# RWKV attention block: the order of key and value channels in the products, and where r by channel comes from

## The chip, the cores and the metric

The kernel runs on one core of a Trainium2 chip. Its engines work side by side: TensorE (PE; its weight loads are PEld) multiplies matrices into PSUM banks, VectorE (DVE) and ScalarE (ACT) work on SBUF and PSUM, GpSimd (POOL) on SBUF alone, SyncE (SP) starts transfers. They wait for each other by semaphores. The metric is the time of one execution in microseconds.

## The reference

Input x is 8 sequences of 1024 tokens with 128 channels. Two blocks follow one another, each as x + layernorm(block(layernorm(x))): an RWKV attention, and a mixture of experts (a shared expert and 8 routed ones, 2 per token). The change touches the attention only. What it computes, with 16 heads of N = 8 channels, and w and u given per head:

```python
xx = jnp.pad(x, ((0, 0), (1, 0), (0, 0)))[:, :Tv] - x        # the token before, minus this one
xk = x + xx * time_maa_k                                     # also xv, xr, xg
r = (xr @ Wr.T)...; k = (xk @ Wk.T)...; v = (xv @ Wv.T)...   # per head
g = gelu(xg @ Wg.T)
def step(state, inp):                                        # over chunks of tokens
    rc, kc, vc = inp
    att = rc @ kc
    yc = att * Wmat @ vc + rc @ state * wb                   # Wmat: powers of w by distance, u on the diagonal
    new_state = ws * state + kc * wk @ vc
    return (new_state, yc)
yn = (y - mean) / jnp.sqrt(var + EPS) * ln_w + ln_b          # per head
out = yn * g @ Wo.T
```

## The kernel before

**Tiles and stages.** The tokens are cut into 16 tiles of 512: a tile holds 128 consecutive tokens (the partitions) of 4 sequences (q = 0 to 3). A first stage runs the attention tile by tile and leaves y of all tiles in SBUF (`yres`). A second stage does the norm, the output projection, the shared expert and the routing; a third runs 71 blocks of routed tokens through the experts; a last one sums and writes. Every engine has its own queue, written out by hand; an engine starts an instruction when the one before it has been issued and its semaphore waits (`wait_ge`) hold.

**One attention tile t.** A chunk is 128 tokens here. Within it y of a head is the sum over n of r[n] times D(k[n] v[m]), where D is a 128x128 matrix of decay powers over tokens. So for each pair of heads hp (8 per tile):

- GpSimd forms z = k[n] v[m] for all n and m (`a_z`, L482): 128 x 512 values, 2 heads x 4 sequences x 8 n x 8 m;
- TensorE multiplies by the decay matrices of the two heads (`a_D`), into one of three banks;
- VectorE multiplies by r[n] (`a_P`, L853) into `pp`;
- after two pairs VectorE sums over n (`a_y`, L861), 1024 values to 128.

The order inside z, the bank and `pp` is (g, n, m), with m innermost, g being head and sequence. `a_P` repeats each r[n] over the 8 values of m; `a_y` reads n as its innermost dimension, so with a step of 8 words.

**The part between chunks.** From tile 2 on, y also gets r times the state. For this TensorE needs r by channel (channels on partitions, tokens along the row). `a_rT` computes it as a projection of its own: six passes of 128x512 in 16-bit floats (hi and lo parts of x and of the weights), into bank 5 (`bkA`). VectorE scales it by a table of decay powers (`a_rTd`, L845), TensorE multiplies it with the state S (`a_YI`) into bank 7 (`bkS`), VectorE adds it to y (`a_yi`, L886). The state itself: GpSimd scales k (`a_kdec`, L494), TensorE multiplies with v (`a_U`, bank 7), VectorE masks (`a_um`, L872; `a_YI` waits for it, since both use bank 7) and adds (`a_S`, L879).

**The input side, ahead by one or two tiles.** VectorE takes statistics (`a_stats`, L824 and L829), GpSimd the reciprocal root (`a_rstd`, L452 to L464), ScalarE normalizes (`a_xn`, L610 to L618), TensorE transposes into bank 5 (`a_xT`, L1299), ScalarE and VectorE split the result into hi and lo (`a_xh`, L604; `a_xl`, L835). TensorE projects k, v and r with tokens on partitions (`a_proj`, six passes of 128x384 for each q) into banks 3 and 4 (`bkK`); ScalarE moves each result to `kvr`, by head (`a_kvr`, L635). g is projected by channel (`a_gT`), and ScalarE applies its function (`a_g`, L641).

**Order.** TensorE's queue for tile t: `a_rT(t)`, then the eight `a_D`, between them the four `a_proj(t+1, q)`, `a_U` after the second, `a_YI` after the fourth, `a_xT(t+2)` after the sixth, `a_gT(t+1)` after the seventh. VectorE's: statistics of t+2, `a_rTd`, then two products and a reduce four times, with `a_um` after the first reduce, `a_S` after the third, `a_xl(t+2)` between the last two products, and `a_yi` last. GpSimd's: the eight `a_z`, with `a_kdec` after the second, `a_rstd(t+2)` after the third and a small copy (`a_edge`) after the fourth. All of TensorE's matmuls go through a helper, so the profile shows them as L1290; `a_xT` is L1299.

Of the kernel before, what the change touches and what calls it, by code (L numbers as in the profile page):

```python
# [8 lines left out]
ALU = mybir.AluOpType  # L9
ACT = mybir.ActivationFunctionType  # L10
AX = mybir.AxisListType
# [55 lines left out]
def build(nc, x, maa_k, maa_v, maa_r, maa_g, decay, faaaa, wr, wk, wv, wg, wo, ln_w, ln_b,  # L67
          wfc_s, bfc_s, wproj_s, bproj_s, w_router, wfc, bfc, wproj, bproj, out):
    ctx = ExitStack()
    with ctx:  # L70
# [45 lines left out]

        WORK = 16100
        work = sb("work", [P, WORK])
        cut_at = [0]

        def cut(n, dt=F32, of=None):
# [20 lines left out]
        w128 = cut(1)  # L142
        hmask = cut(C)
        rTd = cut(TOK)
        kdec = cut(TOK)
# [82 lines left out]
            "a_stats a_mv a_ve a_rstd a_nm a_xc a_xn a_xT a_xh a_edge a_xl a_p a_kvr a_gT a_g "  # L228
            "a_rT a_rTd a_z a_D a_P a_y a_kdec a_U a_um a_S a_YI a_yi "
            "r_set r_const bp_in bp_hi bp_lo "  # L230
# [194 lines left out]
        def _(pool):  # L425
# [41 lines left out]
            def a_edge(t):  # L467

                pool.wait_ge(s["a_p"], Q * (t - 1))
                pool.wait_ge(s["a_gT"], t - 1)  # L470
                pool.wait_ge(s["a_xl"], t - 1)
                if t >= 4:
                    pool.wait_ge(s["a_rT"], t - 3)
                pool.tensor_copy(xT4[t % 2][:, :, :, 0], xT4[t % 2][:, :, :, P]).then_inc(s["a_edge"], 1)

            def a_z(t, hp):
                n = H // 2 * t + hp
                if hp == 0:
                    pool.wait_ge(s["a_kvr"], Q * (t + 1))
                if n >= ZB:  # L480
                    pool.wait_ge(s["a_D"], n - ZB + 1)
                pool.tensor_tensor(  # L482
                    z[n % ZB].rearrange("p (g n m) -> p g n m", n=N, m=N),
                    pair_of(of_head(t, KK), hp).rearrange("p (g n) -> p g n", n=N).unsqueeze(3).to_broadcast([P, 2 * Q, N, N]),
                    pair_of(of_head(t, VV), hp).rearrange("p (g m) -> p g m", m=N).unsqueeze(2).to_broadcast([P, 2 * Q, N, N]),
                    ALU.mult).then_inc(s["a_z"], 1)
# [115 lines left out]
        def _(act):  # L602
# [24 lines left out]
            def a_kvr(t, q):  # L627
                act.wait_ge(s["a_p"], Q * t + q + 1)
                if t >= 2 and q == 0:

                    act.wait_ge(s["a_z"], H // 2 * (t - 1))
                    act.wait_ge(s["a_kdec"], t - 1)
                    act.wait_ge(s["a_U"], t - 1)
                    act.wait_ge(s["a_P"], H // 2 * (t - 1))
                act.activation(kvr[t % 2].rearrange("p (g q n) -> p g q n", q=Q, n=N)[:, :, q, :],  # L635
                               bkK[q % 2][:, 0:3 * C].rearrange("p (g n) -> p g n", n=N), ACT.Copy,
# [182 lines left out]
        def _(dve):  # L819
# [18 lines left out]
            def a_rTd(t):  # L838

                dve.wait_ge(s["a_rT"], t - 1)  # L840
                if t == 2:
                    dve.wait_ge(s["dtab_done"], H + 3)
                else:
                    dve.wait_ge(s["a_YI"], t - 2)
# [3 lines left out]
            def a_P(t, hp):  # L848
                n = H // 2 * t + hp
                dve.wait_ge(s["a_D"], n + 1)  # L850
                if n >= 4:
                    dve.wait_ge(s["a_y"], (n - 4) // 2 + 1)
                dve.tensor_tensor(pp[n // 2 % 2][:, n % 2 * TOK:(n % 2 + 1) * TOK].rearrange("p (g m) -> p g m", m=N),  # L853
                                  bkD[n % ND][:, :].rearrange("p (g m) -> p g m", m=N),
                                  pair_of(of_head(t, RR), hp).unsqueeze(2).to_broadcast([P, 2 * Q * N, N]),
                                  ALU.mult).then_inc(s["a_P"], 1)

            def a_y(t, g):
                n = H // 4 * t + g
                dve.wait_ge(s["a_P"], 2 * n + 2)  # L860
                dve.tensor_reduce(tile_of(yres, t)[:, g * P:(g + 1) * P].rearrange("p (g m) -> p g m", m=N),  # L861
                                  pp[n % 2].rearrange("p (g n m) -> p g m n", n=N, m=N), AX.X, ALU.add)\
                   .then_inc(s["a_y"], 1)
# [51 lines left out]
            for n in range(4):  # L915
                dve.wait_ge(s["w_hi_done"], 2 * n + 2)
                for d in range(2):
# [10 lines left out]
                              ahead[:, :].unsqueeze(1).to_broadcast([P, H, P]), ALU.mult).then_inc(s["dtab_done"], 1)  # L928
            dve.tensor_scalar(rtab, rtab, FC_DESCALE, 0.0, ALU.mult, ALU.add).then_inc(s["dtab_done"], 1)
            dve.wait_ge(s["dtab_done"], 2)  # L930
# [357 lines left out]
        def _(pe):  # L1288
# [18 lines left out]
            def a_proj(t, q):  # L1307
# [5 lines left out]
                if n >= 2:  # L1313
                    pe.wait_ge(s["a_kvr"], n - 1)
                for d, at in ((0, slice(1, X1)), (1, slice(0, P))):
                    i = three(bkK[q % 2][:, 0:3 * C], xT4[t % 2][:, 0, q, at], xT4[t % 2][:, 1, q, at],
# [10 lines left out]

            def a_rT(t):
                pe.wait_ge(s["a_xl"], min(t + 2, TILES))
                for d, at in ((0, slice(1, X1)), (1, slice(0, P))):  # L1330
                    i = three(bkA[:, :].rearrange("p (q s) -> p q s", q=Q), wp4[:, d, 0, RR * C:(RR + 1) * C],
                              wp4[:, d, 1, RR * C:(RR + 1) * C], xT4[t % 2][:, 0, :, at], xT4[t % 2][:, 1, :, at],
                              d == 0, d == 1)
                i.then_inc(s["a_rT"], 1)

            def a_D(t, hp):
                n = H // 2 * t + hp
                pe.wait_ge(s["a_z"], n + 1)
                if n == 0:
                    pe.wait_ge(s["dtab_done"], H + 3)  # L1340
                    pe.wait_ge(s["late_ev"], 3)
# [280 lines left out]
```

## Time and profile before

| | us |
|---|---|
| median of 2 runs | 959.49 (959.31 to 959.67) |
| profiled execution | 957.15, span 955.4 |
| attention stage, to the last addition to y | about 0 to 315 |
| second stage | about 315 to 580 |
| blocks of routed tokens, then the last sum | about 580 to 955 |

In the span TensorE is busy for 712.1 us (75%), VectorE for 742.7 us (78%), ScalarE for 399.2 us (42%), GpSimd for 554.3 us (58%). From tile 2 to tile 13 the attention stage repeats every 18.62 us. Times of rows are in us from the start of the span; the mean of a group is in ns. TensorE's matmuls are pipelined, so a matmul's own duration (381 ns for 512 columns) is longer than the distance to the next one; the busy time of a group counts overlaps once. "issue" in the chain of waits is time in which an engine waited for nothing that the profile shows, which includes waits for a semaphore that came in time for another. The clock share is TensorE's granted clock: 1.00 is 2.4 GHz, 0.50 is 1.2 GHz.

### The profile page before, as it was taken

What the parts mean: (1) busy time and instruction counts of PE and PEld (TensorE: products, weight loads), DVE (VectorE), ACT (ScalarE), POOL (GpSimd) and SP (SyncE); (2) the same over time, 40 slices, a digit from 0 to 9 for tenths busy, and PEclk for the clock granted to TensorE, in tenths of its full rate; (3) what the DMA queues carried; (4) which work ended last, traced back from release to release, by engine and by line L of the source; (5) the groups of instructions that cost most, each with busy time, mean ns of one, the idle gap of its engine ahead of it and who ended that gap; (6) DMA issues with size and microseconds to landing.
All of it is one profiled execution on the core that took longest, in us unless ns stands there. A gap on an engine that the chain in (4) does not pass through costs nothing.

```text
span 955.4 us, 19577 instructions
## 1 busy us (share of the span) xinstructions
PE 712.1 (75%) x5905; PEld 539.1 (56%) x5905; DVE 742.7 (78%) x1783; ACT 399.2 (42%) x938; POOL 554.3 (58%) x634
## 2 busy tenths in 40 slices
PE   3988889898988276777768671899999999999100
PEld 2656666566656155665657451677777777777100
DVE  4898998999899689888888873566666666666597
ACT  6333233223320156555564650444444444444154
POOL 2676566656663117777767786255555555555565
PEclk9999999999999578878798886899999999999655
DMA  7600000000000101111111112222222222221585
GB/s 210 180 1 1 1 0 2 1 1 1 1 1 1 39 24 46 57 46 59 59 47 59 46 60 89 71 69 68 65 72 68 63 67 74 65 69 43 160 234 150
DMA packets 73470, 56.62 MB, mean 59 GB/s; under 512 B 9742, under 2 KB 67898, under 8 KB 73372
## 3 DMA queue, kind: packets, MB, share of 16 engines
q1 hardware_dynamic: 64732, 37.53, 14.2%
q0 software_dynamic: 8640, 17.84, 5.8%
q8 instruction: 54, 0.88, 0.4%
q14 instruction: 44, 0.36, 0.1%
HBM read 27.13 MB, written 24.02 MB: 54 GB/s over the span
## 4 chain that ended last, share of the span: by engine, by line
PE 54%; DVE 22%; issue 11%; POOL 7%; ACT 3%; DMA 1%; SPq 1%; DVEq 0%; ACTq 0%; POOLq 0%
PE bank L1290 50%; DVE work L853 3%; POOL routed_rows L564 3%; DVE xres L1042 2%; PE bank L1428 2%; PE bank L1542 2%; DVE work L994 1%; POOL work L482 1%; DVE work L1015 1%; DVE work L1017 1%; DVE work L1024 1%; DVE work L1062 1%; ACT work L604 1%; DVE work L1074 1%; POOL gres L454 1%
## 5 line engine op out<-in xcount | busy, mean ns | idle before, releaser
L1290 PE MATMUL bank<-work 128*128 128x256 f32 (+10 forms) x1596 | 288.9, 328 | 74.0 <-issue 23.7
L1290 PEld LDWEIGHTS bank<-work 128*128 128x128 f16 (+1 forms) x1596 | 193.1, 142 | 173.3 <-issue 53.4
L585 POOL DMA_INDIRECT routed_out<-work,gres x142 | 158.7, 1117 | 137.8 <-DVE work L1237 115.7
L792 ACT ACTIVATE gres<-bank,pcol 128x256 f32<-128x256 f32 x284 | 111.5, 474 | 151.7 <-PE bank L1290 151.7
L482 POOL TENSOR_TENSOR work<-work 128x512 f32<-128x512 f32 x128 | 139.8, 1115 | 48.4 <-ACT work L635 46.9
L564 POOL DMA_INDIRECT routed_rows<-work x128 | 139.4, 1089 | 37.6 <-issue 36.9
L1290 PE MATMUL bank<-wexp,gres 128*128 x1704 | 133.0, 222 | 0.2
L861 DVE TENSOR_REDUCE yres<-work 128x128 f32<-128x1024 f32 x64 | 128.8, 2012 | 2.2
L1224 DVE TENSOR_SCALAR gres<-gres 128x1024 f16<-128x1024 f32 x71 | 49.3, 695 | 94.8 <-ACT gres L792 94.8
L1290 PEld LDWEIGHTS bank<-wexp,gres 128*128 128x128 f16 x1704 | 107.0, 97 | 16.8 <-issue 1.2
L1290 PE MATMUL bank<-gres,wexp 128*128 128x256 f16 x852 | 109.5, 278 | 2.6 <-issue 0.7
L853 DVE TENSOR_TENSOR work<-bank,work 128x512 f32<-128x512 f32 x128 | 84.3, 682 | 16.5 <-PE bank L1290 16.4
L635 ACT ACTIVATE work<-bank 128x384 f32<-128x384 f32 x64 | 31.2, 489 | 150.8 <-PE bank L1290 150.8
L1290 PEld LDWEIGHTS bank<-gres,wexp 128*128 x852 | 77.3, 99 | 26.5 <-issue 11.1
L1229 DVE SCALAR_TENSOR_TENSOR gres<-gres 128x1024 f16<-128x1024 f32 x71 | 86.2, 1215 | 0.1
L547 POOL TENSOR_TENSOR work<-work,neghalf 128x4 f32<-128x4 f32 x32 | 33.2, 1037 | 60.6 <-DVE work L994 60.5
L1290 PE MATMUL bank<-wexp,work 128*128 128x128 f16 x768 | 60.5, 241 | 3.6 <-DVE work L1115 3.6
L1428 PE MATMUL bank<-ident,work 128*128 128x128 f32 x64 | 17.3, 425 | 58.5 <-DVE work L1024 58.5
L1290 PEld LDWEIGHTS bank<-wexp,work 128*128 128x128 f16 x768 | 55.0, 110 | 4.8 <-DVE work L1115 4.3
L1428 PEld LDWEIGHTS bank<-ident,work 128*128 128x128 f32 x64 | 11.1, 212 | 66.1 <-DVE work L1024 53.2
L1290 PE MATMUL bank<-work,wexp 128*128 128x512 f16 x192 | 48.1, 388 | 0.0
L735 ACT ACTIVATE work<-bank,pcol 128x512 f32<-128x512 f32 x64 | 43.1, 673 | 9.6 <-PE bank L1290 9.6
(174 smaller groups left out, 1031.1 us busy)
## 6 DMA issues: line engine op xcount, KB each, us to landing
gres<-routed_rows SPq DMA_DIRECT2D x71, 130.0 KB
work<-routed_out SPq DMA_DIRECT2D x32, 256.0 KB, 3.3
xres<-in_L_attn_x SPq DMA_DIRECT2D x16, 256.0 KB, 4.9
work<-work SPq DMA_DIRECT2D x16, 256.0 KB, 2.6
out<-work SPq DMA_DIRECT2D x16, 256.0 KB, 2.5
routed_out<-work,gres POOLq DMA_INDIRECT x142
wexp<-in_L_ffn_Wfc SPq DMA_DIRECT2D x8, 256.0 KB, 6.1
wexp<-in_L_ffn_Wproj SPq DMA_DIRECT2D x8, 256.0 KB, 5.8
```

What stands on the lines that cost most here:

```text
L482: pool.tensor_tensor(z[n % ZB].rearrange("p (g n m) -> p g n m", n=N, m=N), pair_of(of_head(t, KK), hp).rearrange("p (g n) -> p g n", n=N) ...
L547: pool.tensor_tensor(rs, var, neghalf[:, :], ALU.pow).then_inc(s[s_out], 1)
L564: pool.indirect_dma_start(xe, bass.IndirectOffsetOnAxis(ap=slotu[u % RB][:, g:g + 1], axis=0), rows[u % RB][k][:, q * ROW:(q + 1) * ROW], ...
L585: pool.indirect_dma_start(ye, bass.IndirectOffsetOnAxis(ap=rin[i % IN][:, r * ROW + C + 1:r * ROW + C + 2].bitcast(U32), axis=0), yout[i % ...
L735: act.activation(h32[j], bkF[n % NF][:, :], ACT.Gelu_apprx_tanh, bias=pcol[:, b:b + 1], scale=FC_DESCALE).then_inc(s["c_gelu"], 1)
L792: act.activation(eg[i % 2][:, j * BLK:(j + 1) * BLK], bkEF[2 * (i % 2) + j // 2][:, (j % 2) * BLK:(j % 2 + 1) * BLK], ACT.Gelu_apprx_tanh, ...
L853: dve.tensor_tensor(pp[n // 2 % 2][:, n % 2 * TOK:(n % 2 + 1) * TOK].rearrange("p (g m) -> p g m", m=N), bkD[n % ND][:, :].rearrange("p (g ...
L861: dve.tensor_reduce(tile_of(yres, t)[:, g * P:(g + 1) * P].rearrange("p (g m) -> p g m", m=N), pp[n % 2].rearrange("p (g n m) -> p g m n", ...
L1224: dve.tensor_scalar(ehh[p], eg[p], H_SCALE, 0.0, ALU.mult, ALU.add).then_inc(s["e_hi"], 1)
L1229: dve.scalar_tensor_tensor(out=ehl[p], in0=eg[p], scalar=H_SCALE, in1=ehh[p], op0=ALU.mult, op1=ALU.subtract).then_inc(s["e_lo"], 1)
L1290: return pe.matmul(o, lhsT, rhs, start=start, stop=stop, **k)
L1428: i = pe.transpose(bkT[:, q * P:(q + 1) * P], yn[:, q * P:(q + 1) * P], ident[:, :])
```

## The change

The products are formed in the order (g, m, n), with the key channel n innermost. GpSimd's `a_z` now repeats each v over n and repeats the run of 8 k values for each m, where it was the other way round. VectorE's `a_P` repeats the run of 8 r values for each m. `a_y` reads `pp` in the order in which it lies, 128 runs of 8.

`a_rT` no longer projects. In `a_kvr` ScalarE, from tile 2 on, first moves the r columns of the projection's bank into a new tile `rtok` (tokens on partitions, 128x128 for each q, semaphore `a_rb`), and `a_rT` is four transposes of it into bank 5. The scale factor that the r table carried is in that move now, so the table's own scaling goes. `a_edge` no longer waits for `a_rT`.

```diff
-        WORK = 16100
+        WORK = 16300
@@
         hmask = cut(C)
+        rtok = cut(TOK)
         rTd = cut(TOK)
@@ a_edge(t), GpSimd
-                if t >= 4:
-                    pool.wait_ge(s["a_rT"], t - 3)
@@ a_z(t, hp), GpSimd
                 pool.tensor_tensor(
-                    z[n % ZB].rearrange("p (g n m) -> p g n m", n=N, m=N),
-                    pair_of(of_head(t, KK), hp).rearrange("p (g n) -> p g n", n=N).unsqueeze(3).to_broadcast([P, 2 * Q, N, N]),
-                    pair_of(of_head(t, VV), hp).rearrange("p (g m) -> p g m", m=N).unsqueeze(2).to_broadcast([P, 2 * Q, N, N]),
+                    z[n % ZB].rearrange("p (g m n) -> p g m n", m=N, n=N),
+                    pair_of(of_head(t, VV), hp).rearrange("p (g m) -> p g m", m=N).unsqueeze(3).to_broadcast([P, 2 * Q, N, N]),
+                    pair_of(of_head(t, KK), hp).rearrange("p (g n) -> p g n", n=N).unsqueeze(2).to_broadcast([P, 2 * Q, N, N]),
@@ a_kvr(t, q), ScalarE
+                if t >= 2:
+                    if t >= 3 and q == 0:
+                        act.wait_ge(s["a_rT"], t - 2)
+                    act.activation(rtok[:, q * C:(q + 1) * C], bkK[q % 2][:, RR * C:(RR + 1) * C], ACT.Copy,
+                                   scale=FC_DESCALE).then_inc(s["a_rb"], 1)
@@ a_rTd(t), VectorE
-                if t == 2:
-                    dve.wait_ge(s["dtab_done"], H + 3)
-                else:
+                if t >= 3:
                     dve.wait_ge(s["a_YI"], t - 2)
@@ a_P(t, hp), VectorE
-                dve.tensor_tensor(pp[n // 2 % 2][:, n % 2 * TOK:(n % 2 + 1) * TOK].rearrange("p (g m) -> p g m", m=N),
-                                  bkD[n % ND][:, :].rearrange("p (g m) -> p g m", m=N),
-                                  pair_of(of_head(t, RR), hp).unsqueeze(2).to_broadcast([P, 2 * Q * N, N]),
-                                  ALU.mult).then_inc(s["a_P"], 1)
+                dve.tensor_tensor(
+                    pp[n // 2 % 2][:, n % 2 * TOK:(n % 2 + 1) * TOK].rearrange("p (g m n) -> p g m n", m=N, n=N),
+                    bkD[n % ND][:, :].rearrange("p (g m n) -> p g m n", m=N, n=N),
+                    pair_of(of_head(t, RR), hp).rearrange("p (g n) -> p g n", n=N).unsqueeze(2).to_broadcast([P, 2 * Q, N, N]),
+                    ALU.mult).then_inc(s["a_P"], 1)
@@ a_y(t, g), VectorE
-                dve.tensor_reduce(tile_of(yres, t)[:, g * P:(g + 1) * P].rearrange("p (g m) -> p g m", m=N),
-                                  pp[n % 2].rearrange("p (g n m) -> p g m n", n=N, m=N), AX.X, ALU.add)\
+                dve.tensor_reduce(tile_of(yres, t)[:, g * P:(g + 1) * P],
+                                  pp[n % 2].rearrange("p (g n) -> p g n", n=N), AX.X, ALU.add)\
@@ setup, VectorE
-            dve.tensor_scalar(rtab, rtab, FC_DESCALE, 0.0, ALU.mult, ALU.add).then_inc(s["dtab_done"], 1)
@@ a_proj(t, q), TensorE
+                if n >= 2 * Q + 2:
+                    pe.wait_ge(s["a_rb"], n - 2 * Q - 1)
@@ a_rT(t), TensorE
+                pe.wait_ge(s["a_rb"], Q * (t - 1))
                 pe.wait_ge(s["a_xl"], min(t + 2, TILES))
-                for d, at in ((0, slice(1, X1)), (1, slice(0, P))):
-                    i = three(bkA[:, :].rearrange("p (q s) -> p q s", q=Q), wp4[:, d, 0, RR * C:(RR + 1) * C],
-                              wp4[:, d, 1, RR * C:(RR + 1) * C], xT4[t % 2][:, 0, :, at], xT4[t % 2][:, 1, :, at],
-                              d == 0, d == 1)
+                for q in range(Q):
+                    i = pe.transpose(bkA[:, q * P:(q + 1) * P], rtok[:, q * P:(q + 1) * P], ident[:, :])
                 i.then_inc(s["a_rT"], 1)
```

TensorE's queue around the start of a tile, before (the 128x256 rows on banks 0 to 2 are `a_D`, bank 6 is `a_gT`, the 128x384 rows `a_proj`; the first row is `a_xT`):

```order
L1299 MATMUL bank5<-ident,work 128x128 x4
L1290 MATMUL bank0<-work 128x256 x2
L1290 MATMUL bank6<-work 128x512 x6
L1290 MATMUL bank1<-work 128x256 x2
L1290 MATMUL bank5<-work 128x512 x6
L1290 MATMUL bank2<-work 128x256 x2
L1290 MATMUL bank3<-work 128x384 x6
L1290 MATMUL bank0<-work 128x256 x2
```

and now:

```order
L1302 MATMUL bank5<-ident,work 128x128 x4
L1293 MATMUL bank0<-work 128x256 x2
L1293 MATMUL bank6<-work 128x512 x6
L1293 MATMUL bank1<-work 128x256 x2
L1337 MATMUL bank5<-ident,work 128x128 x4
L1293 MATMUL bank2<-work 128x256 x2
L1293 MATMUL bank3<-work 128x384 x6
L1293 MATMUL bank0<-work 128x256 x2
```

The six passes of 128x512 on bank 5 have become four transposes (L1337) at the same place; nothing around them moved.

ScalarE's queue from the end of one tile into the next, before (`a_kvr` of q = 2 and 3, `a_xh`, `a_g`, and the next tile's `a_kvr` of q = 0 and 1):

```order
L635 ACTIVATE work<-bank3 128x48x8
L635 ACTIVATE work<-bank4 128x48x8
L604 ACTIVATE work<-bank5 128x4x128
L641 ACTIVATE gres<-bank6 128x512
L635 ACTIVATE work<-bank3 128x48x8
L635 ACTIVATE work<-bank4 128x48x8
```

and now:

```order
L638 ACTIVATE work<-bank3 128x128
L640 ACTIVATE work<-bank3 128x48x8
L638 ACTIVATE work<-bank4 128x128
L640 ACTIVATE work<-bank4 128x48x8
L603 ACTIVATE work<-bank5 128x4x128
L646 ACTIVATE gres<-bank6 128x512
L638 ACTIVATE work<-bank3 128x128
L640 ACTIVATE work<-bank3 128x48x8
L638 ACTIVATE work<-bank4 128x128
L640 ACTIVATE work<-bank4 128x48x8
```

A move of 128x128 (L638) stands ahead of each move of the projection (L640), out of the same bank.

## Rows read from the trace of the kernel before

**Rows 1.** Stretches: start:end, length, busy time (instructions) per engine, clock share, DMA.

```profile
133.17:151.79 18.62, 16.33 (x88) 11.51 (x88) 17.21 (x27) 5.69 (x15) 11.27 (x14) 1.00 0.00 1
282.10:297.00 14.90, 14.20 (x76) 10.46 (x77) 14.22 (x16) 2.49 (x5) 7.56 (x8) 1.00 0.01 1
```

**Rows 2.** Timeline of VectorE, one tile: start us, length us, instruction [idle before <-releaser].

```profile
138.39 0.66 DVE L845 TENSOR_TENSOR work<-bank,work 128x512 f32<-128x512 f32 x1
...
140.28 2.02 DVE L861 TENSOR_REDUCE yres<-work 128x128 f32<-128x1024 f32 x1
142.22 0.68 DVE L872 TENSOR_TENSOR work<-bank,work 128x512 f32<-128x512 f32 x1
...
144.13 2.02 DVE L861 TENSOR_REDUCE yres<-work 128x128 f32<-128x1024 f32 x1
...
147.84 0.69 DVE L853 TENSOR_TENSOR work<-bank,work 128x512 f32<-128x512 f32 x1 [1.10 <-PE bank L1290]
148.57 2.02 DVE L861 TENSOR_REDUCE yres<-work 128x128 f32<-128x1024 f32 x1
150.50 0.74 DVE L879 SCALAR_TENSOR_TENSOR work<-work 128x512 f32<-128x512 f32 x1
```

**Rows 3.** Chain of waits, same tile: start us, length us, what.

```profile
140.12 1.04 POOL work L482
...
142.33 0.67 issue
143.00 4.82 PE bank L1290 x28
```

**Rows 4.** Groups of instructions, same tile: count, busy us, mean ns of one, idle before.

```profile
L861 DVE TENSOR_REDUCE yres<-work 128x128 f32<-128x1024 f32 x4 | 8.1, 2014 | 0.1
...
L1290 PE MATMUL bank<-work 128*128 128x512 f16 x12 | 3.0, 381 | 1.2 <-DVE work L835 1.2
...
L635 ACT ACTIVATE work<-bank 128x384 f32<-128x384 f32 x4 | 2.0, 490 | 10.5 <-PE bank L1290 10.5
...
L1299 PE MATMUL bank<-ident,work 128*128 128x128 f32 x4 | 0.6, 272 | 0.0
...
L641 ACT ACTIVATE gres<-bank 128x512 f32<-128x512 f32 x1 | 0.6, 597 | 1.6 <-PE bank L1290 1.6
```

**Rows 5.** Groups of instructions, whole run, by shape.

```profile
L1229 DVE SCALAR_TENSOR_TENSOR gres<-gres 128x1024 f16<-128x1024 f32 x71 | 86.2, 1215 | 0.1
...
L1224 DVE TENSOR_SCALAR gres<-gres 128x1024 f16<-128x1024 f32 x71 | 49.3, 695 | 94.8 <-ACT gres L792 94.8
...
L994 DVE TENSOR_REDUCE work<-work 128x64 f32<-128x512 f32 x16 | 10.8, 676 | 5.8 <-ACT work L702 5.8
```

**Rows 6.** One line of the setup: its instruction's duration, minimum, median, maximum.

```profile
L901 DVE TENSOR_REDUCE vmean<-bank x1: 291/291/291, 9.7 to 9.7; 128x16 f32<-128x128 f32 x1
```

**Rows 7.** Timeline of GpSimd, same tile.

```profile
138.66 0.20 POOL L452 TENSOR_SCALAR work<-work 128x4 f32<-128x4 f32 x1 [5.11 <-DVE work L829]
...
147.55 2.09 POOL L482 TENSOR_TENSOR work<-work 128x512 f32<-128x512 f32 x2 [2.16 <-ACT work L635]
...
150.60 1.56 POOL L482 TENSOR_TENSOR work<-work 128x512 f32<-128x512 f32 x1
```

**Rows 8.** Timeline of VectorE: first products of tiles 0, 2 and 14.

```profile
30.42 0.69 DVE L853 TENSOR_TENSOR work<-bank,work 128x512 f32<-128x512 f32 x1 [1.53 <-PE bank L1290]
...
64.45 1.28 DVE L853 TENSOR_TENSOR work<-bank,work 128x512 f32<-128x512 f32 x2
...
286.63 1.28 DVE L853 TENSOR_TENSOR work<-bank,work 128x512 f32<-128x512 f32 x2
```

**Rows 9.** Timeline of TensorE: tile 1, and the start of tile 7.

```profile
51.24 4.81 PE L1290 MATMUL bank<-work 128*128 128x256 f32 x24 [2.84 <-POOL work L482]
...
152.50 0.39 PE L1290 MATMUL bank<-work 128*128 128x512 f16 x1 [1.22 <-DVE work L835]
```

**Rows 10.** Stretches: the routing stage.

```profile
347.00:579.00 232.00, 170.16 (x1699) 136.03 (x1697) 199.46 (x751) 129.59 (x229) 162.83 (x177) 0.85 0.16 51
```

More of the change, by code:

```diff
@@ L228, in build @@
             "a_stats a_mv a_ve a_rstd a_nm a_xc a_xn a_xT a_xh a_edge a_xl a_p a_kvr a_gT a_g "
-            "a_rT a_rTd a_z a_D a_P a_y a_kdec a_U a_um a_S a_YI a_yi "
+            "a_rb a_rT a_rTd a_z a_D a_P a_y a_kdec a_U a_um a_S a_YI a_yi "
             "r_set r_const bp_in bp_hi bp_lo "
@@ L1339, in a_D @@
                 if n == 0:
-                    pe.wait_ge(s["dtab_done"], H + 3)
+                    pe.wait_ge(s["dtab_done"], H + 2)
                     pe.wait_ge(s["late_ev"], 3)
```

## The prediction

> **What bounds the kernel now.** I first read the stretch table of one middle tile of the attention stage [rows 1]: in 18.62 us VectorE is busy for 17.21 us, TensorE for 16.33 us, GpSimd for 11.27 us and ScalarE for 5.69 us, with TensorE's clock at its full level (2.4 GHz). Two engines are nearly full, so a sum of busy time settles nothing; what counts is the loop of waits that closes once per tile.
>
> The timeline of VectorE in that tile [rows 2] shows where it stands still. It runs without a gap, except for 1.10 us before the product at 147.84, released by TensorE. The chain of waits for the same tile [rows 3] shows the other half: TensorE waits 0.67 us before 143.00, and the 4.82 us run that starts there ends in the very product that VectorE waits for. What TensorE waited for is the masking of the state update (L872), which starts at 142.22 and lasts 0.68 us [rows 2], so it ends at 142.90. The loop is then:
>
> - VectorE from the product at 147.84 to the end of the next tile's L872, at 142.90 + 18.62 = 161.52: 13.68 us, all back to back;
> - a handover of 0.10 us (142.90 to 143.00);
> - TensorE from 143.00 to 147.84: 4.84 us.
>
> The sum is 18.62 us, exactly the period. So a microsecond taken from VectorE's 13.68 us counts; one taken from the reduce that lies between 142.90 and 147.84 does not, since VectorE then only waits longer for TensorE.
>
> **The change, part by part.**
>
> *The reduce (L861).* It sums over the key channel. Before, consecutive elements that it reads lie 8 words apart, and 1024 of them take 2014 ns [rows 4]. Now they are adjacent. What an adjacent reduce costs is bounded by three rows [rows 5, 6]: a reduce of 512 adjacent elements takes 676 ns, one of 128 takes 291 ns, so 1.003 ns an element and 676 + 512 x 1.003 = 1190 ns for 1024; an operation of 1024 elements with two inputs (L1229) takes 1215 ns. The far bounds are 2 x 676 = 1352 ns (two reduces of half the size, fixed cost paid twice) and 695 ns (a scaling of 1024 elements into 16 bits, L1224, which runs at a faster rate than any reduce in the trace). I take 1200 ns, nearest to the two rows of the same operation: 0.81 us less for each reduce. By the Trainium skill, "Vector Engine (DVE) Microarchitecture Reference", section 5.2 (measured stream behaviour), a stream runs at full rate only in runs of at least two adjacent words, at 1.04 ns a column plus about 75 ns; that would be 1.14 us, and the sum below some 2 us larger. The trace agrees in kind: 1.003 ns an element adjacent, nearly twice that at a step of 8 words. By the same skill, "VectorE: DVE Perf Modes" (the table of operations and modes), a reduce has no faster mode than the plain one; no run here tests the 695 ns bound.
>
> Of the four reduces of a tile, three lie in the 13.68 us (at 148.57, the one after it, and the next tile's like the one at 140.28), and the one at 144.13 lies opposite TensorE's run [rows 2]. So 3 x 0.81 = 2.43 us per tile, unless another chain takes over. The nearest one runs from VectorE's statistics to GpSimd's reciprocal root (138.66), its product (140.12) and TensorE's matmuls, which end at 142.33, where the 0.67 us of waiting begin [rows 3, 7]. Between the statistics and L872 there is one reduce, so its 0.81 us meets a slack of 0.67 us. I count 0.67 to 0.81 for it and take 2.35 us per tile: 18.62 - 2.35 = **16.27 us** a tile.
>
> *The product on VectorE (L853).* The r operand was repeated 8 times per word; now 8 adjacent words are repeated. Same count, same PSUM input; L845, which repeats a run of words, takes 0.66 us against L853's 0.69 [rows 2]. Cost nothing; bounds -0.03 us (L845's time) and +0.45 us each if single words were paid as in the old reduce ((2014 - 1190)/1024 = 0.80 ns an element, x 512 = 0.41, rounded up).
>
> *The product on GpSimd (L482).* Its two operands swap roles; two of them take 2.09 us, and one 1.56 us while VectorE runs L879 [rows 7]. Cost nothing, as both forms were in it already; bounds nothing and +0.5 us (the stretched one). Cover: GpSimd is idle for 7.3 us of a tile [rows 1].
>
> *TensorE (a_rT).* Six passes of 128x512 go: half of the twelve that take 3.0 us, so 1.5 us; four transposes come, 0.6 us by L1299 [rows 4]. TensorE does 0.9 us less per tile (16.33 to 15.4 us of busy time, under the 16.27 us of the new period, but close). None of it lies in the loop: these passes start at 152.50 [rows 9], while VectorE works through its own run [rows 2]. Worth nothing on the path; if this cover were gone it would be worth up to 0.9 us more. The transposes wait for ScalarE's last eviction of the token rows, which starts near the last eviction of the projection, before GpSimd's 147.55 [rows 7]; they start at 152.50 and still wait for the split of x (L835) [rows 9]: 5 us of slack, about 2.6 us when the period is shorter.
>
> *ScalarE.* Four evictions of 128x128 per tile more. From 490 ns for 384 and 597 ns for 512 columns [rows 4] one costs about 490 - 2 x 107 = 276 ns (bounds 0.1 and 0.49 us), 1.1 us a tile on an engine that is busy for 5.69 of 18.62 us. Each stands ahead of the projection's eviction in ScalarE's queue, so GpSimd's first product of the next tile starts about 0.25 us later; it and its two followers end at 152.16 and GpSimd then waits until about 157.3 (138.66 plus a period) for the statistics [rows 7]: hidden. One scaling of a 128x128 table in the setup goes; VectorE waits 1.53 us for TensorE afterwards, at 30.42 [rows 8]: nothing.
>
> *First and last tiles.* From 64.45 to 286.63 there are 12 intervals [rows 8], so 12 x 2.35 = 28.2 us. In tiles 0 and 1 TensorE's run is broken once, by 2.84 us of waiting for GpSimd before 51.24 [rows 9], which traces back to statistics queued behind four reduces; that gap goes, and tile 1 adds a little: 3 us (bounds 0 and 8 x 0.81 = 6.5). Tile 14 meets TensorE's own load, 14.20 us busy in 14.90 [rows 1], less 0.9 for the passes: 14.90 - 13.3 is 1.6, and I take 1.3 us. Tile 15 has no projection beside it and VectorE is full: 4 x 0.81 = 3.2 us. Sum: 28.2 + 3 + 1.3 + 3.2 = 35.7 us. The later stages issue what they issued before.
>
> The profiled execution took 957.15 us (span 955.4): 957.15 - 35.7 = 921.4. The median of the runs is 2.34 us above it, so **924 us**.
>
> **The rivals.**
>
> *A chain through GpSimd takes one reduce back* (chance 0.17). If the chain from the statistics through the reciprocal root is later than I read it, or the stretch that L879 causes (1.56 instead of 1.05 us) [rows 7] lands on the product that TensorE waits for, one reduce per tile stops counting: 12 x 0.81 = 9.7 us less, 933.5 us. For it: the slack of 0.67 us is already smaller than the gain. Against: GpSimd's stretched product now lies 5 us before it is needed. The Trainium skill, "GPSIMD Engine Reference" (key points), has GpSimd and VectorE share their way to SBUF when VectorE has two SBUF inputs, as L879 has; the trace agrees (1.56 us), and by it the time would be this rival's only where the stretched product is one that TensorE waits for.
>
> *The clock of the next stage falls otherwise* (0.10). From 347 to 579 us TensorE's clock averages 0.85 of full speed, a mix of its two levels of 1.2 and 2.4 GHz [rows 10]. The whole stage moves 34 us earlier, and where the low stretches fall against its work may change. If the mean went from 0.85 to 0.80 or 0.90, 170 us of TensorE work would move by 6% or 10 us, most of it covered by VectorE (199 of 232 us busy): up to 8 us either way, 916 or 932 us.
>
> *The reduce is no faster, or the product pays what it gains* (0.08). If the 2014 ns were the price of 1024 elements whatever their order, nothing in the loop would change: 957 to 959 us. If L853 paid the single-word rate, its five calls in the loop would cost 5 x 0.41 = 2.1 of the 2.4 us: about 955 us. Against: the adjacent reduces [rows 5, 6] and L845 [rows 2].
>
> *Slower* (0.05, of which 0.04 beyond 2%). GpSimd becomes the bound. Place: the eight products of a tile. Beside them GpSimd does 11.27 - 8.4 = 2.9 us, so it passes 18.62 us once a product costs 1.97 us; the strided reduce shows that an order of elements can nearly double a price (1.19 to 2.01). At double, 2.1 us each, a tile takes 8 x 2.1 + 2.9 = 19.7 us: 12 x 1.1 = 13 us, and in the first two and last two tiles, all shorter than 18.62 us, some 8 us more: about 980 us. Against: both kinds of operand were read before, only in the other slots.
>
> **How the numbers follow.** The forecast has 0.60, with its own range of 917 to 930 us (reduce at 1352 ns: 5.5 us less gain; the first tiles' bounds: 3 us either way). The range must reach to the first two rivals and to the faster end of the reduce: below, at 695 ns TensorE's 15.4 us would bind a tile, at most 12 x 0.9 = 11 us more; above, 933.5 us and a few us of clock. I say 911 to 940 us. What can be told from no change is 2%, here 19.2 us, so below 940.3 us: forecast, first two rivals: 0.87. Within 2%: the third and the rest of the fourth, 0.09. Slower by over 2%: 0.04.
>
> **What would show it.** Reduce near 1.20 us, product on VectorE still 0.68 us and on GpSimd 1.05 us; a period of 16.2 to 16.4 us; VectorE with one gap per tile, of some 1.9 us, before the same product; TensorE busy for about 15.4 us a tile; the routed stage beginning near 279 us and lasting as long as before. The prediction is wrong if the reduce stays above 1.4 us, if VectorE has a second gap in a tile, if TensorE waits for GpSimd longer than 0.4 us before the fourth pair of heads, or if the stage after 280 us changes by more than 5 us.

## The result and the profile after

The changed kernel takes 924.56 us (median of 2 runs, 924.23 to 924.89) against 959.49 us: a ratio of 0.9636, 95% interval 0.9595 to 0.9677. Timed once more in three rounds beside its variants it came to 923.9 us, ratio 0.9624 (0.9605 to 0.9643). The profiled execution took 924.89 us, its span 923.2 us. In every profile below, the line numbers are those of that kernel.

One middle tile in the stretch table, columns as in [rows 1]:

```profile
127.14:143.38 16.24, 15.35 (x88) 11.33 (x87) 14.13 (x27) 6.35 (x19) 11.30 (x14) 1.00 0.00 1
```

The period is 16.24 us instead of 18.62. TensorE is busy for 15.35 us of it, VectorE for 14.13. The groups of the same tile, beside [rows 4]:

```profile
L481 POOL TENSOR_TENSOR work<-work 128x512 f32<-128x512 f32 x8 | 8.4, 1065 | 1.5 <-ACT work L640 1.5
...
L865 DVE TENSOR_REDUCE yres<-work 128x128 f32<-128x1024 f32 x4 | 4.9, 1220 | 0.1
...
L1293 PE MATMUL bank<-work 128*128 128x512 f16 x6 | 1.5, 381 | 0.0
...
L638 ACT ACTIVATE work<-bank 128x128 f32<-128x128 f32 x4 | 1.1, 279 | 7.6 <-PE bank L1293 7.6
...
L883 DVE SCALAR_TENSOR_TENSOR work<-work 128x512 f32<-128x512 f32 x1 | 0.7, 744 | 0.0
...
L1337 PE MATMUL bank<-ident,work 128*128 128x128 f32 x4 | 0.6, 280 | 0.5 <-DVE work L840 0.5
```

A reduce (L865) takes 1220 ns instead of 2014. GpSimd's product (L481) takes 1065 ns. r by channel is four transposes (L1337) of 0.6 us in all, and four moves on ScalarE (L638) of 279 ns. VectorE's timeline from the first reduce of the tile, beside [rows 2]:

```profile
128.45 1.22 DVE L865 TENSOR_REDUCE yres<-work 128x128 f32<-128x1024 f32 x1
129.59 0.68 DVE L876 TENSOR_TENSOR work<-bank,work 128x512 f32<-128x512 f32 x1
130.19 1.28 DVE L856 TENSOR_TENSOR work<-bank,work 128x512 f32<-128x512 f32 x2
131.50 1.22 DVE L865 TENSOR_REDUCE yres<-work 128x128 f32<-128x1024 f32 x1
133.38 0.69 DVE L856 TENSOR_TENSOR work<-bank,work 128x512 f32<-128x512 f32 x1 [0.66 <-PE bank L1293]
135.22 0.69 DVE L856 TENSOR_TENSOR work<-bank,work 128x512 f32<-128x512 f32 x1 [1.15 <-PE bank L1293]
135.94 1.22 DVE L865 TENSOR_REDUCE yres<-work 128x128 f32<-128x1024 f32 x1
137.08 0.74 DVE L883 SCALAR_TENSOR_TENSOR work<-work 128x512 f32<-128x512 f32 x1
```

It now stands still before two products, 0.66 us at 133.38 and 1.15 us at 135.22. GpSimd's timeline, beside [rows 7]:

```profile
126.84 0.20 POOL L453 TENSOR_SCALAR work<-work 128x4 f32<-128x4 f32 x1 [3.32 <-DVE work L834]
...
128.25 1.07 POOL L481 TENSOR_TENSOR work<-work 128x512 f32<-128x512 f32 x1
...
135.09 2.10 POOL L481 TENSOR_TENSOR work<-work 128x512 f32<-128x512 f32 x2 [1.53 <-ACT work L640]
137.14 1.59 POOL L493 TENSOR_TENSOR work<-work 128x512 f32<-128x512 f32 x1
138.69 1.06 POOL L481 TENSOR_TENSOR work<-work 128x512 f32<-128x512 f32 x1
```

and three rows of the waits of one tile (engine, line, what released it: us, times, longest):

```profile
DVE work L856 <- PE bank L1293: 1.8, 2, 1.1
...
PE bank L1293 <- POOL work L481: 0.4, 1, 0.4
PEld bank L1293 <- issue: 0.2, 1, 0.2
```

TensorE waits 0.38 us for the product at 128.25, which follows the reciprocal root. It did so before the change too, for 0.41 us:

```profile
141.20 1.13 PE L1290 MATMUL bank<-work 128*128 128x256 f32 x4 [0.41 <-POOL work L482]
```

What is gone is the wait behind that one, the 0.67 us of [rows 3]; only TensorE's weight load still waits there, for 0.2 us. Note 137.08 and 137.14: VectorE's state addition (`a_S`, here L883) starts 0.06 us before GpSimd's `a_kdec` (L493), takes 744 ns as before, and `a_kdec` takes 1.59 us instead of 1.05. These 0.06 us turn out to matter.

Where the 35 us came from, by the starts of the first products of tiles on VectorE (before, after, in us):

| | before | after | less | predicted |
|---|---|---|---|---|
| tiles 0 and 1 | 34.03 | 31.70 | 2.33 | 3 |
| tiles 2 to 13 | 222.18 | 193.64 | 28.54 | 28.2 |
| tile 14 | 14.88 | 13.92 | 0.96 | 1.3 |
| tile 15, to its last addition | 13.02 | 9.91 | 3.11 | 3.2 |

That is 34.94 us. The stages behind it took 640.2 us before and 642.9 us in this profile, the second stage at a mean clock of 0.79:

```profile
280.30:547.80 267.50, 188.45 (x1761) 150.85 (x1761) 218.45 (x814) 140.43 (x245) 170.29 (x196) 0.79 0.16 49
```

In the profile of the second timing of the same kernel they took 640.0 us, and from 641.4 to 643.9 us in those of its variants. So the same kernel shows both values, and the 2.7 us are no part of the change.

### The profile page after: what moved, and what is told of

The parts are those of the page before. It is cut to its first block, busy times and chain, and to the rows that moved or that the text cites. A ratio compares the mean times of both kernels' runs of the same rounds, so it can differ in the third digit from the quotient of the medians.

```text
span 923.2 us, 19631 instructions
## 1 busy us (share of the span) xinstructions
PE 701.7 (76%) x5877; PEld 539.6 (58%) x5877; DVE 693.3 (75%) x1782; ACT 408.4 (44%) x994; POOL 554.5 (60%) x634
## 4 chain that ended last, share of the span: by engine, by line
PE 50%; DVE 23%; POOL 10%; issue 9%; ACT 4%; DMA 2%; SPq 1%; DVEq 0%; POOLq 0%; ACTq 0%
PE bank L1293 46%; DVE work L856 3%; POOL routed_rows L563 3%; DVE yres L865 2%; POOL gres L455 2%; PE bank L1432 2%; DVE xres L1045 2%; PE bank L1546 2%; POOL work L481 1%; POOL work L455 1%; DVE work L997 1%; DVE work L1018 1%; DVE work L1020 1%; DVE work L1027 1%; DVE work L829 1%
## 5 line engine op out<-in xcount | busy, mean ns | idle before, releaser
L1293 PE MATMUL bank<-work 128*128 128x256 f32 (+10 forms) x1512 | 269.8, 326 | 48.3 <-issue 16.6
L1293 PEld LDWEIGHTS bank<-work 128*128 128x128 f32 (+1 forms) x1512 | 185.3, 145 | 132.2 <-issue 42.5
L481 POOL TENSOR_TENSOR work<-work 128x512 f32<-128x512 f32 x128 | 134.2, 1072 | 39.5 <-ACT work L640 39.5
L856 DVE TENSOR_TENSOR work<-bank,work 128x512 f32<-128x512 f32 x128 | 85.0, 683 | 30.5 <-PE bank L1293 30.5
L865 DVE TENSOR_REDUCE yres<-work 128x128 f32<-128x1024 f32 x64 | 78.1, 1220 | 2.2
L638 ACT ACTIVATE work<-bank 128x128 f32<-128x128 f32 x56 | 15.6, 279 | 106.1 <-PE bank L1293 106.1
```

Of the source, the lines that this page charges most:

```text
L481: pool.tensor_tensor(z[n % ZB].rearrange("p (g m n) -> p g m n", m=N, n=N), pair_of(of_head(t, VV), hp).rearrange("p (g m) -> p g m", m=N) ...
L865: dve.tensor_reduce(tile_of(yres, t)[:, g * P:(g + 1) * P], pp[n % 2].rearrange("p (g n) -> p g n", n=N), AX.X, ALU.add)\
L1293: return pe.matmul(o, lhsT, rhs, start=start, stop=stop, **k)
```

## Experiments

Each kernel below was timed in three rounds against the kernel before on the same chip. "Period" is the distance between the first products of successive tiles in the middle of the attention stage.

### Which reduces count

The changed kernel, with two of the eight pairs of heads of each tile back in the old order. In `a_z`, `a_P` and `a_y` alike:

```diff
+                if hp // 2 == 1:          # a_y: g == 1; the other kernel: 2
+                    (products or reduce in the order g, n, m)
+                else:
                     (products or reduce in the order g, m, n)
```

> The changed kernel with pairs of heads 2 and 3 of each tile (products and the second reduce) in the old order. Theory of the loop: that reduce lies opposite TensorE's run and is not in the loop; it costs 2.01 us again, VectorE's gap before the sixth product shrinks from about 1.9 to 1.1 us, the period stays at 16.24 us and the whole within 1 to 2 us of the changed kernel (924 to 926.5 us, the excess from the first and last tiles). Rival (VectorE is simply the fullest engine, every reduce counts alike): 16 x 0.8 = 12.7 us more, 937 us; or a quarter of the whole gain, 8.7 us, 933 us.

> The changed kernel with pairs of heads 4 and 5 of each tile (products and the third reduce) in the old order. Theory of the loop: this reduce is in the loop, so the period goes from 16.24 to 17.04 us, and the whole to 934 to 937 us. Rival (every reduce counts a quarter of the gain): 933 us, and then the same as the kernel with the second reduce in the old order.

With the second reduce in the old order: 924.95 us, ratio 0.9619 (0.9589 to 0.965), period 16.24 to 16.25 us. With the third: 937.32 us (just above the 934 to 937 us expected), ratio 0.9751 (0.9718 to 0.9784), period 17.16 us. VectorE's timeline with the second in the old order:

```profile
130.71 1.28 DVE L864 TENSOR_TENSOR work<-bank,work 128x512 f32<-128x512 f32 x2
132.02 2.03 DVE L879 TENSOR_REDUCE yres<-work 128x128 f32<-128x1024 f32 x1
133.96 0.69 DVE L869 TENSOR_TENSOR work<-bank,work 128x512 f32<-128x512 f32 x1
135.74 0.69 DVE L869 TENSOR_TENSOR work<-bank,work 128x512 f32<-128x512 f32 x1 [1.08 <-PE bank L1311]
136.47 1.22 DVE L883 TENSOR_REDUCE yres<-work 128x128 f32<-128x1024 f32 x1
```

The slow reduce (132.02, 2.03 us) has filled the place of the first gap of the changed kernel, and the product at 135.74 still waits 1.08 us for TensorE. And with the third in the old order:

```profile
137.20 1.22 DVE L883 TENSOR_REDUCE yres<-work 128x128 f32<-128x1024 f32 x1
139.08 0.69 DVE L864 TENSOR_TENSOR work<-bank,work 128x512 f32<-128x512 f32 x1 [0.66 <-PE bank L1311]
140.92 0.69 DVE L864 TENSOR_TENSOR work<-bank,work 128x512 f32<-128x512 f32 x1 [1.15 <-PE bank L1311]
141.64 2.02 DVE L879 TENSOR_REDUCE yres<-work 128x128 f32<-128x1024 f32 x1
143.58 0.86 DVE L901 SCALAR_TENSOR_TENSOR work<-work 128x512 f32<-128x512 f32 x1
```

Both gaps are as in the changed kernel, and the slow reduce stands behind them, where nothing absorbs it. The work of both kernels is the same and they are 12 us apart: VectorE's fullness does not set the time, the place in the loop does. The period is 0.12 us longer than the 17.04 us expected: `a_S` (143.58) takes 0.86 us here instead of 0.74. The next pair shows why.

### The two halves of the change

Only the order of the products (the part of the diff in `a_z`, `a_P`, `a_y`), and only the source of r (the rest of it).

> Only the product order is changed; r by channel is still the projection of six passes. Theory (VectorE's reduces carry the gain; the transposes give nothing by themselves, but TensorE's 0.9 us are what keeps it off the path once GpSimd's chain binds): TensorE from the split L835 to its fourth pair of heads has 6.75 us of work against 6.54 us of the chain through GpSimd, so the period is 16.4 to 16.5 us instead of 16.24, and with tile 14 (0.9 us) the whole takes 927 to 930 us. Rival (TensorE's load already binds the new kernel): the whole 0.9 us per tile comes back, period 17.1 us, 937 us. Rival (the transposes are worth nothing): period 16.24, 924 to 925 us.

> Only the source of r by channel is changed; the products keep the old order. Theory: nothing in the loop changes, period 18.62 us, the whole 957 to 959.5 us (tile 14 may give 1 us). Rival (TensorE's load bound the old kernel too, as its share of the chain of waits says): 0.9 us per tile, period 17.7 us, 947 us.

The order alone: 935.29 us, ratio 0.9726 (0.9693 to 0.976), period 17.00 us; the source of r alone: 961.52 us, ratio 1.0008 (0.9994 to 1.0022), period 18.74 us. So the transposes are worth nothing by themselves, and some 10 us once the order is changed. The first result misses my expectation (16.4 to 16.5 us, 927 to 930 us), and lies almost where the rival has it that TensorE's load binds (17.1 us). The timelines of VectorE and of GpSimd in the kernel with the order alone speak for something else:

```profile
139.74 1.22 DVE L862 TENSOR_REDUCE yres<-work 128x128 f32<-128x1024 f32 x1
140.88 1.50 DVE L880 SCALAR_TENSOR_TENSOR work<-work 128x512 f32<-128x512 f32 x1
142.29 0.68 DVE L853 TENSOR_TENSOR work<-bank,work 128x512 f32<-128x512 f32 x1
```

```profile
140.77 1.05 POOL L494 TENSOR_TENSOR work<-work 128x512 f32<-128x512 f32 x1
141.78 1.52 POOL L482 TENSOR_TENSOR work<-work 128x512 f32<-128x512 f32 x1
```

`a_kdec` (L494) starts at 140.77, 0.11 us before `a_S` (L880). Now it is `a_kdec` that takes its normal 1.05 us and `a_S` that takes 1.50 us instead of 0.74 (and GpSimd's next product, L482 at 141.78, then takes 1.52 us beside it). `a_S` stands in the loop, as the chain of waits of this kernel shows:

```profile
140.88 1.50 DVE work L880
142.37 0.60 DVE work L853
142.97 0.61 DVE work L835
143.58 0.05 issue
143.62 12.36 PE bank L1291 x70
```

The last row matters too: from VectorE's split (L835) to the product that VectorE waits for, TensorE works for 12.36 us without a wait, the six passes of `a_rT` among it. With the old source of r, TensorE's own load is in the loop.

17.00 less these 0.76 us is 16.24 us, the period of the changed kernel. A third theory followed: two instructions with two SBUF inputs each, on VectorE and on GpSimd, don't run side by side; the one that starts second pays, and which of the two it is decides 0.75 us per tile. In the changed kernel ScalarE's additional move ahead of the last `a_kvr` delays GpSimd's first product of the next tile, just enough to let `a_S` go first.

### The collision, from both sides

To the kernel with the order alone, a fill of an unused tile on GpSimd:

```diff
+        idle = sb("idle", [P, 256])
@@ a_kdec(t)
+                pool.memset(idle[:, :], 0.0)
                 pool.tensor_tensor(kdec...
```

> The kernel with only the product order changed, and on GpSimd a fill of an unused 128x256 tile ahead of each a_kdec (about 0.25 us of added work, its result is never read). Theory (collision over SBUF): there, a_kdec starts 0.11 us before VectorE's a_S and a_S takes 1.49 us instead of 0.74; the period of 17.00 us is that 0.75 us and nothing else. With a_kdec later by 0.25 us a_S comes first, takes 0.74 us again, a_kdec takes 1.5 to 1.6 us, and the period falls to 16.25 us: 12 x 0.75 = 9 us less than without the fill, about 925 to 927 us. Rival (the six passes of 128x512 themselves bind TensorE): the fill changes nothing, 17.00 us, 933 to 935 us.

And in the changed kernel, ScalarE's two moves swapped:

```diff
@@ a_kvr(t, q)
+                act.activation(kvr...).then_inc(s["a_kvr"], 1)
                 if t >= 2:
                     ...
                     act.activation(rtok...).then_inc(s["a_rb"], 1)
-                act.activation(kvr...).then_inc(s["a_kvr"], 1)
```

> The changed kernel with ScalarE's two moves swapped: first the projection's (a_kvr), then the r columns (a_rb). Same work, same instructions. Theory (collision over SBUF): GpSimd starts 0.18 us earlier after the last a_kvr of a tile, a_kdec then comes about 0.12 us before a_S, a_S takes 1.4 to 1.5 us, and the period goes from 16.24 to 16.9 to 17.0 us: about 9 us more, 933 us. Rival (a shorter wait of GpSimd can only help or do nothing): 924 us or less.

With the fill: 927.23 us (just above the 925 to 927 us expected), ratio 0.9655 (0.9634 to 0.9676), period 16.24 us, where the kernel without it had 935.29 us and 17.00 us. VectorE's and GpSimd's rows:

```profile
138.68 0.74 DVE L882 SCALAR_TENSOR_TENSOR work<-work 128x512 f32<-128x512 f32 x1
```

```profile
138.55 0.31 POOL L495 MEMSET idle<- 128x256 f32 x1
138.82 1.51 POOL L496 TENSOR_TENSOR work<-work 128x512 f32<-128x512 f32 x1
```

`a_S` (138.68, L882) is first, and `a_kdec` (138.82, L496) pays. With the moves swapped: 933.28 us, ratio 0.9722 (0.9699 to 0.9744), period 16.99 us:

```profile
141.24 1.49 DVE L883 SCALAR_TENSOR_TENSOR work<-work 128x512 f32<-128x512 f32 x1
```

```profile
141.13 1.05 POOL L493 TENSOR_TENSOR work<-work 128x512 f32<-128x512 f32 x1
142.13 1.52 POOL L481 TENSOR_TENSOR work<-work 128x512 f32<-128x512 f32 x1
```

`a_kdec` (141.13, L493) is first and `a_S` (141.24, L883) takes 1.49 us. ScalarE releases GpSimd's first product of the next tile 0.17 us earlier here (a wait of 1.36 us in this kernel, 1.53 in the changed one). Work added made one kernel 8 us faster, and starting an engine earlier made the other 9 us slower, in the period by the amount expected (0.76 and 0.75 us).

The collision also accounts for the two remainders: `a_S` took 861 ns on average with the third reduce in the old order and 866 ns with the source of r alone, where the periods were 0.12 us above 17.04 and 18.62. There `a_kdec` starts about 0.74 us before `a_S`, so they meet only for its last 0.3 us. With the third reduce in the old order it runs from 142.84 to 143.89; 0.74 us more would be 144.63, and `a_S` ends at 144.44. The pair above comes out alike: 141.82 + 0.74 = 142.56 against 142.38. So the one that comes second ends as if it had waited for the first, less 0.1 to 0.2 us.

Against the rival: with the fill, the six passes of 128x512 are still there and the period is that of the transposes. But this is a coincidence of lengths, and no proof that TensorE has time to spare there. The chain of waits with the fill still has TensorE's unbroken 12.36 us, from 140.68, and the rest of its loop, on VectorE, has shrunk from 4.64 to 3.88 us. In the changed kernel the loop goes another way, through the reciprocal root on GpSimd, and that one too is 16.24 us long. What the passes cost directly is tile 14 (14.68 against 13.92 us) and 0.3 us in tile 2. In tile 13 it is the collision again, with and without the fill: no `a_kdec` and so no fill stands beside that `a_S`, it takes 1.51 us, and the tile 15.74 us instead of 14.97.

### The chains that remain

The changed kernel with GpSimd's reciprocal root one product later; with `a_YI` later in TensorE's queue; with both.

```diff
@@ GpSimd
-                    if hp == 2 and t + 2 < TILES:
+                    if hp == 3 and t + 2 < TILES:
                         a_rstd(t + 2)
@@ TensorE
                 a_D(t, 3)
-                if t >= 2:
-                    a_YI(t)
                 ...
                 a_D(t, 5)
+                if t >= 2:
+                    a_YI(t)
```

> The changed kernel with GpSimd's reciprocal root one product later, and nothing else. Theory (two chains of nearly the same length): TensorE's wait for GpSimd before the fourth pair of heads goes, but a_YI then waits for the masking of the state update, which ends at almost the same time; the period falls by at most 0.15 us (16.1 to 16.24 us), the whole by 0 to 3 us (gap of tile 1 closed: 1.7 us), 921.5 to 924.5 us. Rival (GpSimd's chain alone binds): the 0.38 us of waiting are gained, period 15.86 us, 918 to 920 us.

> The changed kernel with a_YI moved in TensorE's queue from after the fourth a_D to after the sixth. Theory of the loop: a_YI no longer makes TensorE wait for the masking of the state update, and the sixth product starts 0.9 us earlier; what is left is the chain through GpSimd's reciprocal root, so the period falls by 0.3 to 0.9 us to 15.3 to 15.9 us, 914 to 921 us. Rival (the collision of a_S with GpSimd comes the wrong way round): a_S at 1.2 to 1.5 us and no gain, 922 to 926 us.

> As the kernel with a_YI late, and GpSimd's reciprocal root one product later (after the fourth product instead of the third), so that TensorE's fourth pair of heads no longer waits for VectorE's statistics. Theory: both chains are out of the loop, the period is bound by TensorE's own load (about 14.8 us) and comes to 14.9 to 15.4 us: 12 x 0.9 to 1.3 = 11 to 16 us less than the changed kernel, 909 to 914 us. Rival (collision, or x normalized too late for the transposes after the sixth pair): period above 15.7 us, over 918 us.

The root late: 922.84 us, ratio 0.9611 (0.9592 to 0.963), period 16.24 us. The gain is in tile 1 alone (13.16 instead of 14.85 us). TensorE's timeline has no wait for GpSimd any more, and has a wait of 0.52 us in front of `a_YI` in its place, which starts 0.1 us after L876 ends on VectorE (127.69 + 0.68):

```profile
121.48 6.46 PE L1293 MATMUL bank<-work 128*128 128x256 f32 x36
128.47 4.81 PE L1293 MATMUL bank<-work 128*128 128x128 f32 x28 [0.52 <-issue]
```

`a_YI` late: 919.32 us, ratio 0.9574 (0.9553 to 0.9595), period 15.90 us. Here the wait for GpSimd before the fourth pair is what is left, 0.85 us. From there TensorE runs on without a wait to the last product of the tile, before which VectorE now waits 0.56 us (at 121.95), and the loop closes through the fourth reduce, the statistics and the root; `a_S` is no longer in it:

```profile
122.19 5.60 PE L1293 MATMUL bank<-work 128*128 128x256 f32 x32
128.64 5.70 PE L1293 MATMUL bank<-work 128*128 128x256 f32 x32 [0.85 <-POOL work L481]
```

Both: 909.62 us, ratio 0.9471 (0.945 to 0.9492), period 15.04 and 15.24 us in turn. So the two chains are of one length in the changed kernel, to within 0.1 us: moving the root alone gives nothing in a middle tile, moving `a_YI` alone 0.34 us, both together 1.0 to 1.2 us. The turns are the collision again; VectorE's `a_S` in two successive tiles:

```profile
85.28 1.53 DVE L883 SCALAR_TENSOR_TENSOR work<-work 128x512 f32<-128x512 f32 x1
...
100.65 0.74 DVE L883 SCALAR_TENSOR_TENSOR work<-work 128x512 f32<-128x512 f32 x1
```

The first of them lies in a tile of 15.04 us (from 77.33 to 92.37), the second in the next, of 15.24 us. The expectation below has these two the wrong way round.

With the fill ahead of `a_kdec` added to this kernel:

> The kernel with a_YI late and the reciprocal root late, and the fill of an unused tile ahead of each a_kdec on GpSimd (0.25 us of added work). There every other tile has a_S at 1.5 us and takes 15.24 instead of 15.04 us. Theory (collision): with a_kdec later, a_S is 0.74 us in every tile, the period 15.04 us throughout, the whole 1 to 2 us less, 908 to 909 us. Rival: no change or 0.25 us per tile more for the fill, 910 to 914 us.

It takes 906.81 us, ratio 0.9438 (0.9421 to 0.9455), the best of all here: 5.6% less than before. The period is 14.78 us in every middle tile, better than the 15.04 us that I expected, and the whole lies below the 908 to 909 us expected. So the collision had cost both kinds of tile, one 0.26 us and the other 0.46:

```profile
110.00:124.78 14.78, 14.78 (x88) 11.46 (x87) 14.04 (x27) 6.17 (x21) 11.45 (x15) 1.00 0.01 1
```

TensorE is busy for the whole 14.78 us, and the waits of this tile have no row of TensorE: the stage is at TensorE's own load.

The changed kernel once more, to see what of the first timing was chance:

> The changed kernel once more, unaltered, on the same chip as its variants, for a narrower interval and a second profile. Expected: 924 to 925 us, period 16.24 us, ratio to before 0.962 to 0.966. If the stages after the attention were longer by 2.7 us only by chance in its first profile (642.9 against 640.2 us), they come out anywhere between 640 and 644 us here.

923.9 us, ratio 0.9624 (0.9605 to 0.9643), period 16.24 us, and 640.0 us for the stages behind the attention.

## Why the prediction was right, and where it was lucky

**The loop.** That the third reduce counts and the second, opposite TensorE's run, does not is shown by the pair of kernels with one reduce in the old order: 17.16 and 16.24 us. The first and the fourth were not put back one by one. That they count too rests on the sum: 18.62 - 3 x 0.794 = 16.24 us, and the kernel with the root late, in which TensorE waits for VectorE alone and no longer for GpSimd, has this period.

**The reduce.** 1220 ns against 1200: a saving of 0.79 us instead of 0.81. The row of the operation with two inputs (1215 ns) was nearer than the slope through the smaller reduces (1190 ns). The Trainium skill, "Vector Engine (DVE) Microarchitecture Reference", section 5.2, has 1.0417 ns a column plus about 75 ns after overlap with the neighbouring instructions, so an estimate of 1.14 us, and the trace agrees. Where the next instruction doesn't need the sum, it starts 1.14 us after the reduce (128.45 to 129.59), and before the change 1.94 us after it (140.28 to 142.22, [rows 2]). The prediction set this figure against the 2014 ns that a reduce lasts in the profile, which is 0.08 us longer than that distance; the 2 us more that it drew from it are this mix-up. The saving is 0.80 us either way.

**The second chain.** I counted 2.35 us of 2.43 because the chain through GpSimd had 0.67 us of slack. Measured: 2.38 us, all of 3 x 0.794. So the slack was not 0.67 but about 0.79 us, just what a reduce gives. The kernels with the root late and with `a_YI` late show that both chains bind at once; that the two came out equal is luck.

**The products.** L856 takes 683 ns against 682, L481 1067 ns in the middle tiles. Free, as said.

**TensorE's smaller load.** By itself it is worth nothing in the loop (period 18.74 us with the source of r alone), as said. "None of it lies in the loop" is wrong for the new order, though. With the six passes kept, TensorE's unbroken 12.36 us are the loop, also with the fill, and they give 16.24 us. The term is nothing because this third chain is no longer than the other two (16.24 us as well), and not because the passes have cover: a little more work on TensorE would have counted there.

**ScalarE's additional moves.** Here the step failed. I priced one at 276 ns (279 measured) and called the delay of GpSimd hidden behind its wait for the statistics. GpSimd's products are hidden there, but what GpSimd runs at a given moment isn't. The stretch of GpSimd's product beside L879 was in [rows 7], and I read it as a cost on GpSimd's side only; it is the mild half of a collision whose other half costs 0.76 us in the loop. I put it under the rival with a chain through GpSimd, at 933.5 us, by another way: a stretched product in front of TensorE. The true way leads through `a_S`, and gives nearly the same time (933.3 us with the moves swapped). A margin of 0.06 us decided between 924 and 933 us, and nothing in the prediction had it: the central number was reached with one term left out that happened to be zero. That is luck.

**The first tiles.** I had the 2.84 us of TensorE's waiting in tile 1 go. They shrank to 1.68 us (before 50.09), and tiles 0 and 1 gave 2.33 us instead of 3. The gap closes only with the root late, where tile 1 takes 13.16 us.

**What I said would show it.** I expected one gap of some 1.9 us on VectorE; there are two, of 0.66 and 1.15 us, 1.81 together, since the product before it now also overtakes TensorE. I had named a second gap as a sign against the prediction. It appeared, and the period and the three reduces are as forecast all the same, so the sign was badly chosen. So was the other: TensorE's wait for GpSimd is 0.38 us a tile, under the 0.4 that I had set, but it was 0.41 us before the change already.

**The clock.** In the first profile the second stage ran at a mean of 0.79 and took 267.5 us, where it had 0.81 and 263.8 us before, but the whole of the later stages was back at 640.0 us in the next profile. Nothing near the rival's 8 us appeared.

## What to carry to other kernels

Where two engines are nearly full, find the loop that closes once per iteration, add it up from the timeline until it meets the period exactly, and count a saving only where it lies on it; then look for the next chain and its slack before counting the saving in full. A stretched instruction beside another engine's is a sign that the two exclude each other: check which of them is on the loop and by how much it wins, since a change of 0.2 us elsewhere can turn that round (here ScalarE's 0.17 us). Where it is close, an instruction of no use in front of the one that is off the path can be worth more than removed work.

## What the runs showed of the hardware

- A sum over 8 adjacent words lasts 1.22 us for 1024 elements, with a step of 8 words 2.01 to 2.03 us; the next instruction starts 0.08 us before its end if it doesn't need the result. Repeating single words or runs of 8 words as an operand makes no difference, on VectorE (682 and 683 ns for 512) or GpSimd (1.05 to 1.07 us).
- A `scalar_tensor_tensor` of 128x512 on VectorE with both inputs in SBUF and a `tensor_tensor` of the same size on GpSimd, started within 0.14 us of each other, don't overlap: the first takes its own time (0.74 or 1.05 us), the second 1.5 us (VectorE) or 1.5 to 1.6 us (GpSimd). Started 0.74 us after the one on GpSimd, the one on VectorE takes 0.86 us. Products on VectorE with one input in PSUM, and reduces, kept their times beside GpSimd's work (0.68 and 1.22 us, while four products of GpSimd ran from 129.42 to 133.56).
